# Expert attention: queries and keys projected four steps ahead, the bank copy between the exponents, gating pieces spread over six steps

**Profile.** How to read it: one execution, slowest core, us unless ns; L and a number is a source line. 1 busy time by engine, 2 the same in 40 slices (tenths; PEclk the granted TensorE clock), 3 DMA queues, 4 the chain that set the end, 5 groups by cost and what they waited for, 6 DMA issues and landing times. The chain is left out here.

```text
span 3050.8 us, 61207 instructions
## 1 busy us (share of the span) xinstructions
PE 2807.0 (92%) x23617; PEld 1994.0 (65%) x23617; DVE 2524.1 (83%) x4174; ACT 1557.1 (51%) x3741; POOL 1389.8 (46%) x1537
## 2 busy tenths in 40 slices
PE   7999999997798888989998889899899999999998
PEld 5777777775455555555555555555688888888887
DVE  7888888885888888888888888888788788888886
ACT  6778777775344444444444444444434334343443
POOL 2444344342566666666666666666212222222222
PEclk9999999998899999999999999999999999999999
DMA  3111111110111111111111111113888878788782
GB/s 112 47 42 46 47 54 35 54 40 27 46 42 46 32 42 37 46 42 46 43 46 32 42 37 46 43 44 92 211 190 201 200 174 205 174 204 193 185 200 65
DMA packets 111265, 267.56 MB, mean 88 GB/s; under 512 B 18176, under 2 KB 63872, under 8 KB 94592
## 3 DMA queue, kind: packets, MB, share of 16 engines
q1 hardware_dynamic: 110976, 263.66, 33.9%
HBM read 211.16 MB, written 35.65 MB: 81 GB/s over the span
## 5 line engine op out<-in xcount | busy, mean ns | idle before, releaser
L111 PE MATMUL b_shared<-expert_weights,b_srcT 128*128 128x512 f16 (+1 forms) x3264 | 747.6, 378 | 71.7 <-DVE b_mixed L1097 68.2
L111 PE MATMUL c_acc<-output_weights,c_scaled 128*128 128x256 f16 x4096 | 677.8, 273 | 0.0
L111 PEld LDWEIGHTS b_shared<-expert_weights,b_srcT 128*128 128x128 f16 x3264 | 307.3, 98 | 427.7 <-DVE b_mixed L1097 91.3
L111 PE MATMUL c_acc<-expert_weights,c_scaled 128*128 128x256 f16 x2048 | 559.0, 273 | 6.2 <-DVE c_scaled L1631 6.2
L1245 ACT ACTIVATE b_probs<-b_pair,b_neg_max 128x256 f32<-128x256 f32 x512 | 238.7, 474 | 565.2 <-DVE b_neg_max L1104 565.2
L1743 ACT CAST c_scaled<-c_gated 128x1024 f16<-128x1024 f32 x256 | 259.1, 1012 | 498.2 <-DVE c_gated L1624 285.4
L935 POOL TENSOR_TENSOR b_partial<-b_mixed 128x512 f32<-128x512 f32 x256 | 349.2, 1364 | 302.4 <-DVE b_mixed L1097 291.4
L317 POOL TENSOR_SCALAR a_probs<-a_probs,a_inv_sum 128x256 f32<-128x256 f32 x512 | 256.4, 519 | 438.5 <-DVE a_inv_sum L380 438.5
L111 PEld LDWEIGHTS c_acc<-output_weights,c_scaled 128*128 128x128 f16 x4096 | 401.2, 98 | 48.6 <-issue 0.3
L1631 DVE TENSOR_TENSOR c_scaled<-c_gated,c_scaled 128x1024 f16<-128x1024 f32 x256 | 312.0, 1219 | 98.2 <-ACT c_scaled L1743 93.8
L1097 DVE TENSOR_TENSOR b_mixed<-b_shared,b_gate 128x512 f32<-128x512 f32 x512 | 348.0, 680 | 0.8 <-PE b_shared L111 0.8
(11 more groups left out here) (139 smaller groups left out, 5101.6 us busy)
## 6 DMA issues: line engine op xcount, KB each, us to landing
expert_weights<-gateT_scratch SPq DMA_DIRECT2D x256, 512.0 KB, 11.6
b_crossed<-b_plain SPq DMA_DIRECT2D x512, 32.0 KB, 2.0
headsT_scratch<-b_headsT SPq DMA_DIRECT2D x64, 256.0 KB, 2.8
expert_weights<-headsT_scratch SPq DMA_DIRECT2D x32, 512.0 KB, 11.3
a_raw_next<-in_b_weights SPq DMA_DIRECT2D x16, 656.0 KB, 4.0
b_raw_next<-in_c_wo SPq DMA_DIRECT2D x16, 512.0 KB, 4.0
a_x_in<-in_x SPq DMA_DIRECT2D x16, 256.0 KB, 3.0
a_ctx_raw<-in_ctxT SPq DMA_DIRECT2D x16, 256.0 KB, 4.2
```

Of the source, the lines that this page charges most:

```text
L111: mm = nc.tensor.matmul(out, lhs(a), rhs(b), start=(first and n == 0), stop=(last and n == len(PASSES) - 1))
```

**Old kernel.**

- time, median of 3 runs: 3053.68 us (3046.96 to 3054.3)
- profiled execution: 3052.62 us, span 3050.8 us
- TensorE (PE) busy: 2807.0 us, 92%
- VectorE (DVE) busy: 2524.1 us, 83%
- ScalarE (ACT) busy: 1557.1 us, 51%
- GpSimd (POOL) busy: 1389.8 us, 46%
- granted TensorE clock, mean: 0.985

**Task.**

```python
def _gate(x, Wsel):
    s = jax.nn.sigmoid(jnp.einsum('bsd,hed->bhse', x, Wsel))
    _, idx = jax.lax.top_k(s, K)              # K = 2 of E = 8 experts
    mask = jax.nn.one_hot(idx, E, dtype=s.dtype).sum(-2)
    return s * mask
...
q = _rope(jnp.einsum('bsd,hdp->bhsp', x, Wq))
k = _rope(jnp.einsum('bsd,hdp->bhsp', x, Wk))
gv = _gate(x, Wsel_v)
v = jnp.einsum('bsd,bhse,hedp->bhsp', x, gv, Wv)
att = jax.nn.softmax(jnp.einsum('bhsp,bhtp->bhst', q, k) / np.sqrt(P), axis=-1)
o = jnp.einsum('bhst,bhtp->bhsp', att, v)
go = _gate(x, Wsel_o)
return jnp.einsum('bhsp,bhse,hepd->bsd', o, go, Wo)
```

**Modification.** Queries and keys are projected, copied, sent across and rotated four steps ahead instead of three, and added and split three ahead instead of two. ScalarE copies their bank between the exponents of the first and the second head instead of after both and after the high part. The transposed input of the next batch row moves from its first step to the last step of the row ahead of it, and what feeds it (load, moments, normalising, store) moves with it. The gating pieces lie in six steps instead of five. What lies ahead of the loops is put in a matching order.

```diff
             if s == 0 and i + 1 < B:
-                names.append(("xT", i + 1, 0, 0))
-            if s == 1 and i + 1 < B:
                 names.append(("sel", i + 1, 0, 0))
             if s == 7:
                 names += [("gT", i, st, 0) for st in range(ST)]
+                if i + 2 < B:
+                    names.append(("xT", i + 2, 0, 0))
...
-            ahead = [("qk", g + 3, 0, 0)] if g + 3 < STEPS else []
+            ahead = [("qk", g + 4, 0, 0)] if g + 4 < STEPS else []
...
-                    if PAIRS * i + s + 3 < STEPS:
-                        cross(PAIRS * i + s + 3)
+                    if PAIRS * i + s + 4 < STEPS:
+                        cross(PAIRS * i + s + 4)
...
-                if g + 2 < STEPS:
-                    scale_crossed(g + 2)
+                if g + 3 < STEPS:
+                    scale_crossed(g + 3)
...
                 dve.wait_ge(copied, g + 1)
+                if g >= 2:
+                    dve.wait_ge(qk_split, g - 1)
...
-            GATES_AT = {2: range(0, 3), 3: range(3, 7), 4: range(7, 12), 5: range(12, 15), 6: range(15, GATE_STEPS)}
+            GATES_AT = {1: range(0, 4), 2: range(4, 6), 3: range(6, 8), 4: range(8, 11), 5: range(11, 14),
+                        6: range(14, GATE_STEPS)}
...
+                if s == 0 and place == 0 and more:
+                    x_low(i + 1)
+                if g == 0:
+                    make_gates(0, (1,), range(6 * place, min(6 * place + 6, GATE_STEPS)))
                 if place < 2:
                     return
-                if s == 0 and more:
-                    x_low(i + 1)
-                if s == 1:
+                if s == 0:
+                    if 0 < i < B - 2:
+                        normalise(i + 2)
                     next_low_part(i)
-                    if i + 2 < B:
-                        moments_of(i + 2)
                 if s in GATES_AT and more:
                     make_gates(i + 1, (0, 1), GATES_AT[s])
-                if s == 7 and i + 2 < B:
-                    normalise(i + 2)
+                if g == 4:
+                    moments_of(2)
+                if g == 6:
+                    normalise(2)
+                if s == 7 and i + 3 < B:
+                    moments_of(i + 3)
...
-                if g + 2 < STEPS:
-                    across(g + 2)
+                if g + 3 < STEPS:
+                    across(g + 3)
                 if ahead:
                     mix(g + 1, 0, 1)
-                if g + 3 < STEPS:
-                    along(g + 3)
+                if g + 4 < STEPS:
+                    along(g + 4)
                 if ahead:
                     mix(g + 1, 1, 0)
                 between(g, 1)
-                if g + 2 < STEPS:
-                    qk_low(g + 2)
+                if g + 3 < STEPS:
+                    qk_low(g + 3)
...
                 values_high(g)
+                if g + 4 < STEPS:
+                    copy_qk(g + 4)
                 if g + 1 < STEPS:
                     exponent(g + 1, 1)
-                if g + 2 < STEPS:
-                    qk_high_part(g + 2)
                 if g + 3 < STEPS:
-                    copy_qk(g + 3)
-                if s == 0:
-                    act.wait_ge(next_loaded, 16 * i + 16)
-                    nc.scalar.activation(next_high[:, i, :], raw_next[:], ACT.Copy, scale=WS).then_inc(next_rounded, 1)
+                    qk_high_part(g + 3)
+                if s == 7 and i + 1 < B:
+                    round_next(i + 1)
...
-                if g + 3 < STEPS:
-                    project_qk(g + 3)
+                if g + 4 < STEPS:
+                    project_qk(g + 4)
```

More of the change, by code:

```diff
@@ L784, in extra_jobs @@
                 names += [("gT", i, st, 0) for st in range(ST)]
-            return names
-        order = [("xT", 0, 0, 0), ("qk", 0, 0, 0), ("sel", 0, 0, 0), ("qk", 1, 0, 0), ("qk", 2, 0, 0)]
-        order += [("v", 0, k, st) for k in range(2) for st in range(ST)]
+                if i + 2 < B:
+                    names.append(("xT", i + 2, 0, 0))
+            return names
+        order = [("xT", 0, 0, 0), ("qk", 0, 0, 0), ("sel", 0, 0, 0)] + [("qk", n, 0, 0) for n in range(1, 4)]
+        order += [("v", 0, k, st) for k in range(2) for st in range(ST)] + [("xT", 1, 0, 0)]
         for g in range(STEPS):
             values_of = [("v", g + 1, k, st) for k in range(2) for st in range(ST)] if g + 1 < STEPS else []
-            ahead = [("qk", g + 3, 0, 0)] if g + 3 < STEPS else []
+            ahead = [("qk", g + 4, 0, 0)] if g + 4 < STEPS else []
             order += values_of[0:2] + ahead + values_of[2:4] + extra_jobs(g)
@@ L884, in _ @@
             store_src(0)
+            cross(2)
             store_src(1)
-            cross(2)
+            cross(3)
             for i in range(B):
@@ L890, in _ @@
                 for s in range(PAIRS):
[L891 to L894, removed]
+                    if (i == 0 and s == 7) or (s == 1 and 0 < i < B - 2):
+                        store_src(i + 2)
+                    ahead = [n for n in ((2,) if PAIRS * i + s == 1 else (i + 3,) if s == 3 else ()) if n < B]
+                    for n in ahead:
+                        sp.wait_ge(src_stored[n % 2], 16 * (n // 2))
                         settle(sp, t)
-                        wait_done(sp, "xT", i, 0, 0)
+                        wait_done(sp, "xT", n - 2, 0, 0)
                         settle(sp, t)
-                        load_x(i + 2)
+                        load_x(n)
                     if s in store_heads_at:
@@ L965, in _ @@
             scale_crossed(1)
+            rstd_of(1)
             for k in range(2):
                 sum_halves(0, k)
-            rstd_of(1)
+            scale_crossed(2)
             for g in range(STEPS):
@@ L977, in _ @@
                     sum_halves(g + 1, 0)
-                if s == 2 and i + 2 < B:
+                if s == 0 and 0 < i < B - 2:
                     rstd_of(i + 2)
+                if g == 5:
+                    rstd_of(2)
                 if g + 1 < STEPS:
@@ L1127, in _ @@
             x_low(0)
+            moments_of(1)
             dve.wait_ge(rope_loaded, 32)
@@ L1130, in _ @@
             along(1)
-            make_gates(0, (0,), range(0, 5))
+            make_gates(0, (0,), range(0, 3))
+            normalise(1)
+            make_gates(0, (0,), range(3, 5))
             across(0)
@@ L1138, in _ @@
             mix(0, 0, 0)
+            across(1)
+            mix(0, 0, 1)
             along(2)
-            mix(0, 0, 1)
-            across(1)
             mix(0, 1, 0)
             qk_low(1)
+            along(3)
             mix(0, 1, 1)
-            moments_of(1)
-            normalise(1)
-            GATES_AT = {2: range(0, 3), 3: range(3, 7), 4: range(7, 12), 5: range(12, 15), 6: range(15, GATE_STEPS)}
+            across(2)
+            qk_low(2)
+            GATES_AT = {1: range(0, 4), 2: range(4, 6), 3: range(6, 8), 4: range(8, 11), 5: range(11, 14),
+                        6: range(14, GATE_STEPS)}
             def between(g, place):
@@ L1155, in between @@
                     scale_gates(i)
-                if i == 0 and s < 3:
-                    make_gates(0, (1,), range(6 * s + 2 * place, min(6 * s + 2 * place + 2, GATE_STEPS)))
+                if s == 0 and place == 0 and more:
+                    x_low(i + 1)
+                if g == 0:
+                    make_gates(0, (1,), range(6 * place, min(6 * place + 6, GATE_STEPS)))
                 if place < 2:
                     return
-                if s == 0 and more:
-                    x_low(i + 1)
-                if s == 1:
+                if s == 0:
+                    if 0 < i < B - 2:
+                        normalise(i + 2)
                     next_low_part(i)
-                    if i + 2 < B:
-                        moments_of(i + 2)
                 if s in GATES_AT and more:
                     make_gates(i + 1, (0, 1), GATES_AT[s])
-                if s == 7 and i + 2 < B:
-                    normalise(i + 2)
+                if g == 4:
[4 more added lines that the diff above has]
+                    moments_of(i + 3)
             for g in range(STEPS):
@@ L1271, in read_extra, with round_next @@
                     read_gates(i, n)
+            def round_next(i):
+                act.wait_ge(next_loaded, 16 * i + 16)
+                nc.scalar.activation(next_high[:, i, :], raw_next[:], ACT.Copy, scale=WS).then_inc(next_rounded, 1)
             x_high(0)
@@ L1278, in _ @@
             qk_high_part(0)
+            copy_qk(3)
             for k in range(2):
@@ L1281, in _ @@
             qk_high_part(1)
+            x_high(1)
+            qk_high_part(2)
+            round_next(0)
             for g in range(STEPS):
@@ L1405, in _ @@
             project_qk(2)
+            project_qk(3)
             values(0, 0, 0)
@@ L1410, in _ @@
             values(0, 1, 1)
+            turn_x(1)
             for g in range(STEPS):
```

**Forecast.** Expert attention was taken as bound by TensorE and VectorE in turns, by TensorE once the copy wait goes; about 77 of 138 us of TensorE's waits returned gave 2,977 us, between 2,945 and 3,030.

**After the run.** The kernel now needs 3.3% less time.

The kernel takes 2949.22 us (median of 4 runs, 2944.39 to 2952.91), against 3051.4 us before in the same comparison: 102 us less, ratio 0.9665 with a 95% interval of 0.9646 to 0.9685.

What follows compares the result with a forecast made beforehand.

Steps and rivals of the forecast that it cites:

- The main cause: Expert attention: copying before the second pair of exponents, over 1 us earlier, removes nearly all VectorE waiting, 98.7 us in 900.
- The two engines take turns at setting the pace: Expert attention: of 300 us TensorE works 266.26, VectorE 257.57; without the copy wait TensorE sets the pace.
- The term that was mis-sized: Expert attention: TensorE's waits, 96 us in 900, about 138 over 1,300; a bit over half return, about 77.
- the wait of the scores for the low part of queries and keys: Expert attention: TensorE waits 34.1 us in 900 for the low part, listed among its waits for VectorE.
- The gating spread: Expert attention: four gating pieces in one step make TensorE wait 1.01 us; over six steps bursts fit better; no gain sized.
- Going four steps ahead takes the rotation's copy, DMA and product out of the way.: Expert attention, queries and keys: the longer look-ahead clears these three operations from the way; no size given.
- It adds no work on any engine.: Whole change: no engine gets added work; VectorE keeps 258 us of work in 300, TensorE 266.
- The way to the other side: Expert attention: copy delays second exponents, transposes come 0.2 us later in 128 steps, no mix sooner: 3,079 us; slower: 0.06.
- The start of the stage: Start of expert attention: gains or loses a few us.

**Why the prediction was right in direction and range, and too low in the gain.**

The forecast was 2,977 us, between 2,945 and 3,030; the kernel took 2949.22 us. The gain of 102 us was forecast as about 77.

**The main cause: VectorE no longer waits for ScalarE's copy of the queries and keys.** Right, and shown from both sides. The kernel before with only the copy moved between the exponents took 2956.49 us against 3047.25, 91 us less, and the wait fell from 98.7 to 4.1 us in 900. The kernel after with only the copy put back behind the exponents took 3053.15 us: nothing is left of the gain in time. Per batch row of 8 steps (86.8 us before, 79.0 after) the early copy alone brought 6.2 us, and putting it back cost 6.4 us, so both sides give the same size.

**The two engines take turns at setting the pace, and without the wait TensorE sets it.** Right. From before to after, VectorE's idle time fell by about 141 us before the cosine product and grew by 19 us before the low part of the probabilities and by 7 us each before the mixes, the low part of queries and keys and the norm: some 100 us less. Its busy time in 13 batch rows stayed (965.1 and 965.8 us) while they took 100.6 us less. After, TensorE is busy 292 of 300 us in the middle of the stage.

**The term that was mis-sized: how much of TensorE's waits comes back.** I took 138 us of waits over the stage and "a bit over half" of them, 77 us. Measured in 900 us they fell from 96.5 to 29.9 us, over two thirds. The stage was also taken too short, as 1,300 us: it begins near 760 us, and the output stage's first matmul starts at 2173.3 us before and 2067.1 after. I had left the wait of the scores for the low part of queries and keys standing as a second wait of its own; with the copy moved alone it fell from 34.1 to 0.2 us, because the low part stands behind the product in VectorE's fixed order and was late for the same reason. A product on time ends both waits.

**A term that the sum left out: TensorE's own busy time.** With the same matmuls it fell from 1010.0 to 994.4 us over 13 batch rows, 16 of the 101 us that they gained; the other 85 are idle time. The mean granted clock of these rows rose from 0.98 to 1.00. In the kernel before it is 0.50, the level of 1.2 GHz, from 1026 to 1029 us, right behind one of the 3.0 us waits that TensorE has once in each batch row (not every one of them is followed by such a fall); in the kernel after, those waits are gone and the mean from 890 to 2050 us is 1.00.

**The gating spread.** Right that it helps, but I gave it no size. With the 17 pieces back in five steps the kernel took 2972.31 us, 23 us more than with six; TensorE then waits once in each batch row for about 3 us. Per batch row the sixth step is worth 1.5 us. The 91 us of the copy and these 23 add up to more than 102, since the rest of the change costs time at the start of the stage: the kernel with five gating steps is 16 us slower than the one with the copy alone, though its batch rows are as fast (80.5 and 80.6 us), and it reaches step 16 at 961.2 us instead of 943.9. Of that start the fourth step ahead takes about 5 us (955.8 us with it, 951.0 without); how the rest divides over the moved input and norm and the other order ahead of the loops was not run.

**"Going four steps ahead takes the rotation's copy, DMA and product out of the way."** Wrong. The kernel after with three steps ahead took 2942.72 us, ratio to before 0.9659 against 0.9665. Its batch rows take 79.1 us against 79.0. With the fourth step but the copy put back behind the exponents, the product still waits 89.1 us in 900 for it: the copy was late within its own step, and one step more does not change its place in ScalarE's order or that of the product in VectorE's.

**"It adds no work on any engine."** True of the count of instructions, and of VectorE's time as a whole (2524.1 and 2522.0 us busy), but not of each operation: the low part of queries and keys went from 688 to 787 ns on average. It starts during a GpSimd operation in 125 of 128 steps, where it did in 15 before; other pieces became shorter by as much.

**The way to the other side** (the copy delays the second exponents, and the transposes behind them) hardly happened: in the kernel after, the transposes' weight loads wait 4.6 us in 900 for the exponents. The exponents end well ahead of the transposes, which TensorE reaches only after the values.

**The start of the stage**, where I allowed a few microseconds, costs more after: the first probabilities are transposed at 789.1 us instead of 778.2. After one batch row, at step 8, the kernel is still 5 us behind (876.4 us against 871.3), and at step 16 it is 2 us ahead. The gain of the steps covers it.

**What to carry to other kernels.**

When an engine with a fixed order waits once in every step for a copy on an engine with slack, move that copy up in the other engine's order before anything else; here that one move was 91 of 102 us. Look at what stands behind the waiting instruction: its late followers show up as separate waits on other engines, and here one of them went with it. Do not count on the same from shuffling the waiting engine's order: putting other work there brought 14 us here, as each piece had a time of its own at which its input came. And when a change also moves what lies ahead of the loops, compare the steady steps and the start of the stage by themselves: a total that did not move can hide a gain in the one and a loss in the other.

**What the runs showed that I had not expected.**

- Taking the waiting product about 1.4 us later in VectorE's order cut its 147 us of idle time to 3 and brought 14 us: 48 and 47 us came back as waits for the values and the probabilities, and 47 us as a low part that took 1053 instead of 688 ns.
- Where VectorE's low part started during a GpSimd operation and was held up, it ended 0.55 us behind that operation, in every one of the kernels.
- With everything but the early copy the scores' wait for the low part (34.1 us in 900) was gone, and a batch row took 85.4 us instead of 86.8, yet the time stayed at 3053.15 us: the start of the stage had become 15 us longer.
- The moved input and norm, with the fourth step ahead, brought no gain: with them, the early copy and the gating in five steps the kernel took 2972.31 us, with the early copy alone 2956.49 us. The batch rows are equal, and the difference lies in the start of the stage.
